# Decay and carry on ScalarE: per-partition factors replaced by a register and by constants

## The diff under test

The factor of each decay was a column of the tile `neg_a`, which holds the same number in all partitions. Now ScalarE loads the 16 numbers into 16 of its registers once, before the first chunk's decays, and each decay names a register as its factor. The carry and halo copies took their 0 or 1 from a column of the tile `keep`; now they take it as a constant of the instruction. The tile `keep` and its two memsets go, and the counts that wait for the set-up go down by one or two.

```diff
-        keep = sb("keep", [P, CHUNKS + 1], where=a_only)
...
+        def keep(c):
+
+            return 0.0 if c % PER_SEQ == 0 and c < CHUNKS else 1.0
...
-            nc.gpsimd.memset(keep[:], 1.0).then_inc(setup, 1)
...
-            nc.gpsimd.memset(keep[:, 0:CHUNKS:PER_SEQ], 0.0).then_inc(setup, 1)
-            pool.wait_ge(setup, 9)
+            pool.wait_ge(setup, 7)
...
-                    nc.scalar.activation(xp[:, :, 0:HALO], xp[:, :, T:T + HALO], ACT.Copy, scale=keep[:, c:c + 1]).then_inc(halo_ready, 1)
+                    nc.scalar.activation(xp[:, :, 0:HALO], xp[:, :, T:T + HALO], ACT.Copy, scale=keep(c)).then_inc(halo_ready, 1)
...
-                nc.scalar.activation(carry[:, n, :], h[:, n % 2, :, T - 1], ACT.Copy, scale=keep[:, c + 1:c + 2]).then_inc(carry_ready, 1)
+                nc.scalar.activation(carry[:, n, :], h[:, n % 2, :, T - 1], ACT.Copy, scale=keep(c + 1)).then_inc(carry_ready, 1)
...
+            rate = [nc.scalar.alloc_register(f"rate{n}") for n in range(NS)]
+
             def scan(c, between):
                 par = c % 2
                 if c == 0:
                     act.wait_ge(a_ready, 2)
+                    for n in range(NS):
+                        nc.scalar.reg_load(rate[n], neg_a[0:1, n:n + 1].bitcast(I32))
...
-                        nc.scalar.activation(decay_half(k)[:, :, 1:], dt[:, par, 2 * i:2 * i + 2, 1:], ACT.Exp, scale=neg_a[:, n:n + 1]).then_inc(decay_ready, 1)
+                        nc.scalar.activation(decay_half(k)[:, :, 1:], dt[:, par, 2 * i:2 * i + 2, 1:], ACT.Exp, scale=rate[n]).then_inc(decay_ready, 1)
```

More of the change, by code:

```diff
@@ L665, in _ @@
             sp.dma_start(w_out_sb[:], w_out.rearrange("(k p) n -> p k n", p=P)).then_inc(weights_in, 16)
-            sp.wait_ge(setup, 7)
+            sp.wait_ge(setup, 6)
             w_x_rows = w_x.rearrange("(k p) n -> p k n", p=P)
@@ L807, in _ @@
             nc.gpsimd.memset(ones[:], 1.0).then_inc(setup, 1)
-            pool.wait_ge(setup, 7)
+            pool.wait_ge(setup, 6)
             nc.gpsimd.affine_select(out=ident[:], in_=ident[:], compare_op=ALU.is_equal, fill=0.0, base=0,
                                     pattern=[[-1, P]], channel_multiplier=1).then_inc(setup, 1)
-            nc.gpsimd.memset(keep[:, 0:CHUNKS:PER_SEQ], 0.0).then_inc(setup, 1)
-            pool.wait_ge(setup, 9)
+            pool.wait_ge(setup, 7)
             def norm(c, n):
@@ L984, in _ @@
             nc.scalar.preload_act_table_set("natural_log_exp_and_others")
-            act.wait_ge(setup, 9)
+            act.wait_ge(setup, 7)
             def take(name, c, dst, src):
@@ L1371, in _ @@
         def _(dve):
-            dve.wait_ge(setup, 9)
+            dve.wait_ge(setup, 7)
             def make_diagonals():
@@ L1614, in _ @@
         def _(pe):
-            pe.wait_ge(setup, 9)
+            pe.wait_ge(setup, 7)
             def select(row):
```

## What the kernel has to compute

```python
x = x + mamba(layernorm(x))
x = x + ffn(layernorm(x))

# mamba: 512 inner channels, 16 states
xp, res = split(x @ W_in.T)
xc = silu(causal_conv4(xp) + conv_b)
B, C, dt = split(xc @ W_x.T)                    # 16, 16 and 1 columns
dt = softplus(dt @ W_dt.T + b_dt)
A = -exp(A_log)                                 # one number for each of the 16 states
h = exp(A * dt_t) * h + dt_t * B_t * xt         # step by step along the sequence
y_t = C_t @ h + D * xt
out = silu(y + res) @ W_out.T

# ffn: 1024 hidden, ternary weights with a scale s for each output
h = silu(w1(x) * s1) * (w2(x) * s2)
h = gelu(h1(h) * t1);  h = gelu(h2(h) * t2);  out = w3(h) * s3
```

## The kernel as it stood

| what | value |
|---|---|
| time, median of 3 (lowest to highest) | 2728.4 us (2726.94 to 2728.78) |
| span of the profiled execution | 2725.9 us |
| busy over the span: PE / DVE / ACT / POOL | 94% / 86% / 81% / 80% |
| busy in 900 to 1500 us of pass A: PE / DVE / ACT / POOL | 579.0 / 569.7 / 515.1 / 521.5 us |
| decays, L1207: 128x510, 1024 of them | 698.8 us busy, mean 687 ns |
| carry copies, L1179: 128x4, 510 of them | 153.0 us busy, mean 300 ns |
| scans, L1408: 128x512, 1024 of them | 1195.6 us busy, mean 1205 ns |

### One profiled run, no edit

One profiled execution on the slowest core, in us unless ns is written; L12 is line 12 of the kernel. 1 busy time (PEld: TensorE's weight loads), 2 busy tenths in 40 slices (PEclk: granted clock), 3 DMA queues, 4 the chain that ended last, 5 costly groups with the idle time before them and its releaser, 6 DMA issues. The chain is left out here.

```text
span 2725.9 us, 52681 instructions
## 1 busy us (share of the span) xinstructions
PE 2555.0 (94%) x18562; PEld 2339.7 (86%) x18562; DVE 2349.3 (86%) x2767; ACT 2217.3 (81%) x4560; POOL 2168.3 (80%) x1696
## 2 busy tenths in 40 slices
PE   6679999999999999999999999999987999999999
PEld 5558888888888888888888888888877899999999
DVE  4999999999999999999999999999994277777676
ACT  7898888888888888888888888888877677777774
POOL 3788888888888888888888888888884586676763
PEclk8889999999999999999999999999989999999999
DMA  6112211211121112121112112111132222222220
GB/s 235 39 49 65 70 59 60 71 59 59 60 67 60 63 60 71 63 72 66 60 59 71 59 59 63 63 59 63 60 139 66 78 78 94 93 94 94 93 94 33
DMA packets 130187, 199.01 MB, mean 73 GB/s; under 512 B 16384, under 2 KB 93312, under 8 KB 129920
## 3 DMA queue, kind: packets, MB, share of 16 engines
q1 hardware_dynamic: 129920, 195.57, 22.0%
HBM read 144.68 MB, written 50.86 MB: 72 GB/s over the span
## 5 line engine op out<-in xcount | busy, mean ns | idle before, releaser
L1408 DVE TENSOR_TENSOR_SCAN h<-banks,ub 128x512 f32<-128x512 f32 x1024 | 1195.6, 1205 | 40.9 <-ACT banks L1207 34.0
L872 POOL TENSOR_TENSOR ub<-u,b_row 128x1020 f32<-128x1020 f32 x512 | 1216.5, 2376 | 0.3 <-issue 0.2
L1421 DVE SCALAR_TENSOR_TENSOR acc<-banks,c_tok,acc 128x512 f32<-128x512 f32 x1024 | 717.8, 735 | 77.5 <-PE banks L1756 77.2
L1207 ACT ACTIVATE banks<-dt,neg_a 128x510 f32<-128x510 f32 x1024 | 698.8, 687 | 67.1 <-DVE h L1408 66.0
L1756 PE MATMUL banks<-ident,h 128*128 128x128 f32 x4096 | 598.9, 278 | 100.6 <-DVE acc L1421 64.2
L1756 PEld LDWEIGHTS banks<-ident,h 128*128 128x128 f32 x4096 | 479.6, 143 | 189.5 <-DVE h L1408 108.9
L1744 PE MATMUL banks<-act_high,h_rounded 128*128 128x256 f32 x2048 | 515.7, 291 | 8.3 <-POOL act_low L899 6.7
L1744 PE MATMUL banks<-act_low,h_rounded 128*128 128x256 f32 x2048 | 495.6, 281 | 0.0
L1744 PEld LDWEIGHTS banks<-act_high,h_rounded 128*128 128x128 f32 x2048 | 388.7, 190 | 15.0 <-issue 14.4
L1744 PEld LDWEIGHTS banks<-act_low,h_rounded 128*128 128x128 f32 x2048 | 389.2, 190 | 0.1
L871 POOL TENSOR_TENSOR ub<-b_u,enter 128x4 f32<-128x4 f32 x512 | 106.2, 207 | 262.5 <-DVE h L1408 253.5
(11 more groups left out here) (157 smaller groups left out, 5514.8 us busy)
## 6 DMA issues: line engine op xcount, KB each, us to landing
b_row<-b_scratch SPq DMA_DIRECT2D x128, 512.0 KB, 4.0
z_scratch<-z_out SPq DMA_DIRECT2D x128, 256.0 KB, 2.1
zl_raw<-z_scratch SPq DMA_DIRECT2D x32, 1024.0 KB, 7.1
x_sb<-in_x SPq DMA_DIRECT2D x32, 256.0 KB, 4.3
x_res<-in_x SPq DMA_DIRECT2D x32, 256.0 KB, 3.3
h_full<-in_h SPq DMA_DIRECT2D x2, 4096.0 KB, 18.1
x_scratch<-x_sb SPq DMA_DIRECT2D x32, 256.0 KB, 2.8
out_e<-x_scratch SPq DMA_DIRECT2D x16, 512.0 KB, 3.9
```

What stands on the lines that cost most here:

```text
L872: nc.gpsimd.tensor_tensor(ub[:, n % 2, :, 1:], u[:, :, 1:], b_row[:, n // QUARTER % 2, n % QUARTER:n % QUARTER + 1, 1:].to_broadcast([P, E ...
L1207: nc.scalar.activation(decay_half(k)[:, :, 1:], dt[:, par, 2 * i:2 * i + 2, 1:], ACT.Exp, scale=neg_a[:, n:n + 1]).then_inc(decay_ready, 1)
L1408: nc.vector.tensor_tensor_scan(h[:, n % 2, 2 * i:2 * i + 2].rearrange("p e t -> p (e t)"), banks[:, k % DECAYS, :], ub[:, n % 2, 2 * i:2 * ...
L1421: nc.vector.scalar_tensor_tensor(out=acc[:, par, q], in0=turned[q], scalar=c_tok[:, par, q, n:n + 1], in1=acc[:, par, q], op0=ALU.mult, op ...
```

## Measured

The edit hardly moved the run time (-0.43%).

The changed kernel takes 2715.39 us (median of 5, 2712.78 to 2716.86), the kernel before 2727.29 us (median of 5): ratio 0.9957, 95% interval 0.9944 to 0.9969. That is 11.9 us less. Executions of one kernel scatter by some 4 us and more.

A forecast was written before the change was run, and what follows sets the result against it. The prediction took VectorE and TensorE, both nearly full, to bound pass A, where alone the change acts. From 2728.4 us, -9.6 for the shorter stall and +1.5 for the register loads gave 2720 us, range 2708 to 2732.

The forecast's parts named there:

- The price of a factor in a tile: On ScalarE in pass A, each decay and carry copy loses 0.10 us, if a register is as cheap as a constant.
- Most of ScalarE's saving becomes waiting: In pass A, nearly all of about 153 us of saved ScalarE work becomes longer waiting for VectorE.
- The stall of the Silu visit: Behind each chunk's first Silu visit in pass A, VectorE's stall of about 0.87 us falls by about 0.3 us.
- All 32 chunks alike: In pass A, the stall's fall of about 0.3 us a chunk counts over 32 chunks: -9.6 us.
- The loads: Ahead of the first decays, 16 register loads take 3 to 5 us once, adding 1 to 2 us.
- The strongest way to slower: On ScalarE, register instructions cost 0.10 us more, stalls grow 0.2 us a chunk, loads take 15 us: about 2750 us.

## Review

### Why the prediction was nearly right, and what it left out

The forecast was 2720 us with a range of 2708 to 2732; measured were 2715.4. The direction and the mechanism in the even chunks held. The sum lacked two stretches and took one term too large. That it still came within 5 us is partly luck: the forecast had 9.6 us for the shorter stall, where the even chunks gave 5.8, and nothing for the first three chunks, which gave 5.1 before the loads; the two errors partly cancel.

**The main cause.** The time fell because each decay and each carry copy on ScalarE became 0.09 us shorter (687 to 596 ns, 300 to 209 ns). This shortened the kernel where VectorE had been waiting for ScalarE, and hardly elsewhere. In the 28 even chunks (3 to 30) this is one place a chunk, the stall for the first decay behind the Silu table's visit: it fell from 24.2 to 16.6 us, and the stretch from 1779.9 to 1774.1. In chunks 0 to 2, where ScalarE also checks and rounds weights, the same cheaper instructions gave 5.1 us, of which the register loads took back 1.9; VectorE's waits for decays there fell from 9.8 to 6.9 us with constants and no loads. With constants in those three chunks and the last alone, chunks 0 to 2 fell from 186.8 to 181.7 us and the even chunks not at all; with constants in the even chunks alone, those fell by 7.2 us and chunks 0 to 2 by 0.3.

**The price of a factor in a tile: right.** The forecast had 0.10 us for each decay and carry copy, if a register is as cheap as a constant. Measured were 91 ns on the decay (687 to 596) and the carry copy at 209 ns against 300. A register is as cheap as a constant: 596 and 595 ns. The Trainium skill, ScalarE: Activation LUTs, section "What ACT_TABLE_LOAD costs", gives about 93 ns for each [128,1] pointer operand, here the column of a tile; this case's rows agree, with 91 ns on both instructions.

**Most of ScalarE's saving becomes waiting: right.** ScalarE's busy time fell by 129 us and its idle time grew by 116 (508.6 to 624.6); its waits for VectorE ahead of decays alone grew from 66.0 to 118.8 us. The wait of VectorE for transposes stayed (63.9 and 64.1 us in the even chunks).

**The stall of the Silu visit: right mechanism, a little too large.** The forecast had 0.3 us a chunk, 0.10 each for the last carry copy and decay ahead of the Silu table's visit and for the first decay behind it. The stall itself fell by 0.27 us a chunk (7.6 us over 28). The stretch fell by 0.21. The missing part came back as busy time of VectorE, 1691.3 to 1692.8 us. Why is open: with an unused tile in the removed table's place the even chunks took 1772.6 us against 1774.1 without it, but the kernel with constants for the carries alone, which lacks the table too, had VectorE busy for 1691.2 us, as before. The steps can be seen one by one: constants for the carries alone take 2.5 us off the stall, registers for the decays alone 5.2, both 7.6.

**All 32 chunks alike: this step failed.** The forecast multiplied the stall of one even chunk by 32. The first three chunks are not like it, as ScalarE is full with weight checks there, and the forecast had no term for them. Their term is -5.1 us before the loads.

**The loads: guess right.** The forecast put the 16 loads at 3 to 5 us and their cost at 1 to 2 us. They held ScalarE for 4.71 us, the first scan began 2.5 us later (42.86 against 40.37), and 1.9 us of that were left when chunk 3 began (183.6 us with loads, 181.7 without).

**The last chunk: not forecast.** It gave 4.0 us in the traced pair, a third of the difference, and this is not the saving itself. In the traced execution of the kernel before, TensorE's granted clock fell to 0.50 while ScalarE rounded the late weights (mean 0.72 over 12 us), and VectorE waited 5.15 us for a transpose; in that of the changed kernel it stayed at 1.00 there and fell only behind these 12 us. A kernel with constants everywhere had the fall and took 168.2 us for this stretch, like before (168.0); one with decays still read from the tile was spared it and took 165.0. So the cheaper instructions' own share of the 4.0 us is small: nothing where both had the fall (168.2 against 168.0), 1 to 2 us where neither had it (164.0 and 163.0 against 165.0). Whether the change makes the fall there rarer, or the traced executions happened to differ, was not settled: each kernel has one trace. The gain as a whole doesn't hang on it, as at the same mean granted clock of an execution (0.982, 0.983, 0.984) the changed kernel's runs were 13.0, 11.0 and 10.5 us faster than those of the kernel before. Single executions of one kernel differ by 4 us and more, so a difference of a few us between two of them shows nothing by itself.

**The strongest way to slower didn't occur.** It had an instruction with a register cost 0.10 us more than before and each load over 1 us; a decay cost 0.09 us less and a load 0.29 us.

What the parts are worth: registers for the decays alone measured 2714.9 us, the full change 2715.4, constants for carries and halos alone 2723.7. The registers bring nearly all of the gain; the constants help alone but add nothing measurable to the whole time on top of them.

### What to carry to other kernels

An instruction of ScalarE that takes a per-partition factor from a tile pays about 0.09 us for it. Where all partitions hold the same number, a constant or a register saves that, but count the saving only where another engine waits for ScalarE: here 129 us of it bought 12. Cut the program into stretches of unlike work before multiplying a per-chunk saving: three start chunks gave 5.1 us, 28 even ones 7.2 at most with the same constants. And when a small difference is to be explained, compare stretches between the same marks of the program; where the instructions were the same they agreed to 0.4 us (1780.3 and 1779.9), while whole times scattered by four.

### What the runs showed that I had not expected

- Granted clock: a fall to 0.50 in one place of the last chunk of pass A (mean 0.72 over 12 us) goes with 3 to 5 us more (168.0 to 168.3 against 163.0 to 165.0 us in that stretch). TensorE's waits just ahead of it don't tell the cases apart: 1.04 and 1.52 us in the changed kernel, which kept the clock, 1.03 and 1.53 in the one with constants and no loads, which lost it.
- Mean granted clock of an execution: in 26 runs of the kernel before it lay between 0.981 and 0.984, and the time fell with it from 2728.5 to 2725.9 us in the mean. Differences between whole times of two or three us can be the clock alone.
- Two kernels that differ only in a tile of 132 bytes a partition, which moves later tiles, took 1772.6 and 1774.1 us for the even chunks. That the layout does it isn't shown, as another kernel without the tile lost nothing.
- 16 register loads from a tile by ScalarE took 4.71 us, 0.29 each.
- With registers alone the even chunks were the shortest of all, 1771.6 us, though the carry copy took 0.30 us: 1.0 us less than with constant carries in the same layout. Its waits are not shorter: 62.4 against 64.2 us for transposes, but 19.0 against 16.5 for decays. VectorE's busy time is less, 1690.1 against 1691.8 us, and the rows don't say why.
- The mean duration of VectorE's scans rose from 1204 to 1214 ns in the even chunks of the kernel whose even chunks were left as before, and that stretch took 1780.3 against 1779.9 us: a mean that is 10 ns up is no sign of a slower engine. It was 1205 and 1206 ns with an unused tile and with carries alone, and 1215 in the other kernels.
